# Mixture-of-experts pairs: the gate and up products run three pairs ahead of the down product, and TensorE's loop edge moves

### What does this kernel compute?

```python
def _clamped_swiglu(x, wg, wu, wd):
    g = jnp.clip(x @ wg.T, -ALPHA, ALPHA)
    u = jnp.clip(x @ wu.T, -ALPHA, ALPHA)
    return jax.nn.silu(g) * u @ wd.T

def _L0_ffn_ref(hidden, ...):                    # E = 32 experts, K = 4, I = 128, D = 256
    scores = jnp.sqrt(jax.nn.softplus(flat @ router_w.T))
    _, idx = jax.lax.top_k(scores + expert_bias, K)
    topv = jnp.take_along_axis(scores, idx, axis=1)
    topv = topv / (topv.sum(axis=-1, keepdims=True) + 1e-20)
    ...
    out = sum over experts of probs[:, e] * _clamped_swiglu(flat, gate_w[e], up_w[e], down_w[e])
    return out + _clamped_swiglu(flat, shared_gate_w, shared_up_w, shared_down_w)

x = x + 0.5 * _L0_ffn_ref(_layernorm(x), ...)
x = x + _L0_attn_ref(_layernorm(x), ...)
x = x + 0.5 * _L0_ffn_ref(_layernorm(x), ...)
```

### Which lines change?

Gate and up of a pair now come three pairs ahead of its down product instead of two. TensorE's round ends behind gate and up: the down product of a pair is the first instruction of the next step. The clipped gate and up (`guc`) have four buffers instead of two, the down product four PSUM banks (5, 6, 7, 1) instead of two, and the turned rows one bank (0) instead of two. Gate and up wait for the clip of the pair that used their bank. VectorE does clip, gate, add instead of clip, add, gate. At the front three gate and up products come before the first transpose of hid, with matmuls of `warm` in fours; at the end three shared down products lie between the last pairs' transposes and down products, in the order 0, 2, 1, 3, where one did before.

```diff
--- before.py
+++ after.py
@@ -28,6 +28,8 @@
 
 NPAIR = ST + E - 1
 YRING = 4
+LEAD = 3
+Y_BANKS = (5, 6, 7, 1)
 XRING = 4
 POOL_TILES = 2
 UNROLL = 8
@@ -35,10 +37,10 @@
 GROUP_DONE = 16 * 2 * (GROUP // PIECE)
 PEELED = 4
 TURN_ROUNDS = (ST - 4 - PEELED) // UNROLL
-ROUNDS = (NPAIR - 3 - PEELED) // UNROLL
-
-assert UNROLL == GROUP and PEELED + 2 + UNROLL <= 2 * GROUP and GROUP * (TURN_ROUNDS + 1) == E
-assert TURN_ROUNDS * UNROLL == ST - 4 - PEELED and ROUNDS * UNROLL == NPAIR - 3 - PEELED
+ROUNDS = (NPAIR - LEAD - PEELED) // UNROLL
+
+assert UNROLL % 4 == 0 and PEELED % 4 == 0 and UNROLL == GROUP and PEELED + LEAD + UNROLL <= 2 * GROUP and GROUP * (TURN_ROUNDS + 1) == E
+assert TURN_ROUNDS * UNROLL == ST - 4 - PEELED and ROUNDS * UNROLL == NPAIR - LEAD - PEELED
 HID = 4 * D
 KH = HID // P
 HALF = T // 2
@@ -56,6 +58,7 @@
 DVE_SUMS = tuple(tuple(t for t in range(NT) if t not in pools) for pools in POOL_SUMS)
 OUT_ORDER = (0, 1, 2, 4, 3, 6, 5, 7)
 KEY_BANKS = (6, 7, 0, 1)
+SHARED_ORDER = (0, 2, 1, 3)
 NVEC = 10
 G1, B1, G2, B2, TMF, MK, MV, MR, CMK, CMR = range(NVEC)
 LOG1P_DEG = 11
@@ -167,10 +170,11 @@
         cursor[0] = D
         xsT_all = cut(ST, KD, P)
         xsT = cut(2, KD, P)
-        guc = cut(2, 2 * I)
+        guc = cut(4, 2 * I)
         sg = cut(2, I)
         hid = cut(2, I)
         hidT = cut(2, P)
+        assert cursor[0] <= 12288 - XRING * D
         xs_start = cursor[0] = 12288 - XRING * D
         xs = cut(XRING, D)
         xs_end = cursor[0]
@@ -515,11 +519,12 @@
                 invert(1, k_inverted)
 
 
-                def turn_x(s, r, loaded):
+                def turn_x(r, loaded, kept):
 
                     pe.wait_ge(xs_in[r], loaded)
+                    pe.wait_ge(xsT_kept, kept)
                     for k in range(KD):
-                        mm = pe.transpose(bank[s % 2][:, k * P:(k + 1) * P], xs[:, r, k * P:(k + 1) * P], ident[:])
+                        mm = pe.transpose(bank[0][:, k * P:(k + 1) * P], xs[:, r, k * P:(k + 1) * P], ident[:])
                     mm.then_inc(xs_turned, 1)
 
                 def nth(s):
@@ -533,9 +538,9 @@
 
                 def gate_up(j, u, e):
 
-                    due = pe.lower_val(j + (base + 1))
+                    due = pe.lower_val(j + (f * (NPAIR + 1) + 1))
                     for k in range(KD):
-                        mm = pe.matmul(bank[2 + u][:, 0:2 * I], xsT[:, u, k, :], w_gu[:, bass.ds(e, 1), k, :],
+                        mm = pe.matmul(bank[2 + u % 2][:, 0:2 * I], xsT[:, u % 2, k, :], w_gu[:, bass.ds(e, 1), k, :],
                                        start=(k == 0), stop=(k == KD - 1))
                         if k == 0:
 
@@ -544,23 +549,26 @@
 
                 def turn_hid(j, u):
                     pe.wait_ge(hid_ready, j + (base + 1))
-                    pe.transpose(bank[4][:, 0:P], hid[:, u, :], ident[:]).then_inc(hid_turned, 1)
+                    pe.transpose(bank[4][:, 0:P], hid[:, u % 2, :], ident[:]).then_inc(hid_turned, 1)
 
                 def down(j, u, e):
 
                     due = pe.lower_val(j + (base + 1))
-                    pe.matmul(bank[5 + u][:, 0:D], hidT[:, u, :], w_d[:, bass.ds(e, 1), :], start=True, stop=True) \
+                    pe.matmul(bank[Y_BANKS[u % 4]][:, 0:D], hidT[:, u % 2, :], w_d[:, bass.ds(e, 1), :], start=True, stop=True) \
                         .wait_op(hidT_copied, due, "sem-ge").then_inc(y_done, 1)
 
-                def pairs(at, count, turn):
-
-                    e = experts_of(at, count + 4)
+                def pairs(at, count, turn, first=False):
+
+                    e = experts_of(at + 1, count + 4)
                     for v in range(count):
-                        turn_hid(at + v, v % 2)
+                        if not first or v:
+                            down(at + (v - 1), v + 3, e[v])
+                        turn_hid(at + v, v)
                         if turn is not None:
-                            turn_x(v, v % XRING, turn + 16 * (v // XRING))
-                        gate_up(at + (v + 2), v % 2, e[4 + v])
-                        down(at + v, v % 2, e[2 + v])
+                            turn_x(v % XRING, turn + 16 * (v // XRING), at + (f * ST + v + 4))
+
+                        pe.wait_ge(clipped, at + (base + v + 2))
+                        gate_up(at + (v + LEAD), v + LEAD, e[v + 1 + LEAD])
 
                 def shared_down(f, b):
 
@@ -574,37 +582,33 @@
 
                     pe.wait_ge(experts_in, 2 * GROUP_DONE)
                 pe.wait_ge(pairs_ready, f + 1)
-                e = experts_of(0, 4)
+                e = experts_of(2, LEAD)
 
                 pe.wait_ge(sh_clipped, 2 * (f + 1))
                 warm(16)
-                for s in range(2):
-                    turn_x(s, s, nth(s))
-                for j in range(2):
-                    gate_up(j, j, e[2 + j])
-
-                    pe.wait_ge(xsT_kept, f * ST + j + 1)
-                    turn_x(2 + j, 2 + j, nth(2 + j))
-                    warm(8)
-                pairs(0, PEELED, nth(4))
+                for s in range(4):
+                    turn_x(s, nth(s), f * ST + s)
+                    if s == 3:
+
+                        pe.wait_ge(clipped, base + 1)
+                    if s != 1:
+                        gate_up(max(s - 1, 0), max(s - 1, 0), e[max(s - 1, 0)])
+                    warm(4)
+                pairs(0, PEELED, nth(4), True)
                 with pe.Fori(0, TURN_ROUNDS) as i:
 
                     pe.wait_ge(experts_in, i * GROUP_DONE + 2 * GROUP_DONE)
                     pairs(i * UNROLL + PEELED, UNROLL, i * (16 * UNROLL // XRING) + nth(4 + PEELED))
                 with pe.Fori(TURN_ROUNDS, ROUNDS) as i:
                     pairs(i * UNROLL + PEELED, UNROLL, None)
-                last = NPAIR - 1
-                e = experts_of(last - 2, 8)
-                turn_hid(last - 2, last % 2)
-                gate_up(last, last % 2, e[4])
-                down(last - 2, last % 2, e[2])
-                for j in range(last - 1, NPAIR):
-                    turn_hid(j, j % 2)
-                    if j < last:
-                        shared_down(f, 0)
-                    down(j, j % 2, e[j - last + 4])
-                for b in range(1, 4):
-                    shared_down(f, b)
+                rest = NPAIR - LEAD
+                e = experts_of(rest + 1, LEAD + 1)
+                down(rest - 1, rest - 1, e[0])
+                for n in range(LEAD):
+                    turn_hid(rest + n, rest + n)
+                    shared_down(f, SHARED_ORDER[n])
+                    down(rest + n, rest + n, e[n + 1])
+                shared_down(f, SHARED_ORDER[LEAD])
 
 
             def turn(n):
@@ -769,9 +773,9 @@
                     act.wait_ge(sh_clipped, 2 * f + half + 1)
                     nc.scalar.activation(sh_g[:, half, :], sh_g[:, half, :], ACT.Silu).then_inc(sh_silu, 1)
 
-                def keep_x(s, u):
+                def keep_x(s):
                     act.wait_ge(xs_turned, s + (f * ST + 1))
-                    nc.scalar.copy(xsT_all[:, bass.ds(s, 1)], bank[u][:, 0:D].rearrange("p (a k c) -> p a k c", a=1, k=KD)).then_inc(xsT_kept, 1)
+                    nc.scalar.copy(xsT_all[:, bass.ds(s, 1)], bank[0][:, 0:D].rearrange("p (a k c) -> p a k c", a=1, k=KD)).then_inc(xsT_kept, 1)
 
                 def tiles_of(at, count):
                     return nc.values_load_multi_w_load_instructions(
@@ -789,41 +793,46 @@
 
                 def silu(j, u):
                     act.wait_ge(clipped, j + (base + 1))
-                    nc.scalar.activation(sg[:, u, :], guc[:, u, 0:I], ACT.Silu).then_inc(silu_done, 1)
+                    nc.scalar.activation(sg[:, u % 2, :], guc[:, u, 0:I], ACT.Silu).then_inc(silu_done, 1)
 
                 def pairs(at, count, keep):
 
-                    t = tiles_of(at + 4, count)
+                    t = tiles_of(at + (2 + LEAD), count)
                     for v in range(count):
                         copy_hid(at + v, v % 2)
                         if keep:
-                            keep_x(at + (v + 4), v % 2)
-                        copy_x(at + (f * ST + v + 4) if keep else ST * (f + 1), (v + 1) % 2, t[v])
-                        silu(at + (v + 2), v % 2)
+                            keep_x(at + (v + 4))
+                        copy_x(at + (f * ST + v + 5) if keep else ST * (f + 1), (v + 1 + LEAD) % 2, t[v])
+                        silu(at + (v + 2), (v + 2) % 4)
 
 
                 act.wait_ge(sh_h_ready, 2 * (f + 1))
                 act.wait_ge(pairs_ready, f + 1)
-                t = tiles_of(0, 4)
+                t = tiles_of(1, 1 + LEAD)
 
                 act.wait_ge(xs_turned, f * ST + 1)
                 nc.scalar.copy(xsT[:, 0], bank[0][:, 0:D].rearrange("p (k c) -> p k c", k=KD)).then_inc(xsT_copied, 1)
-                keep_x(0, 0)
-                keep_x(1, 1)
+                keep_x(0)
+                keep_x(1)
+                copy_x(f * ST + 2, 1, t[1])
+                keep_x(2)
```

(57 more changed lines are left out.)

### What did one profiled run look like?

One profiled execution on the slowest core, in us unless ns is written; L12 is line 12 of the kernel. 1 busy time (PEld: TensorE's weight loads), 2 busy tenths in 40 slices (PEclk: granted clock), 3 DMA queues, 4 the chain that ended last, 5 costly groups with the idle time before them and its releaser, 6 DMA issues.

```text
span 459.6 us, 7847 instructions
## 1 busy us (share of the span) xinstructions
PE 383.4 (83%) x2244; PEld 300.2 (65%) x2245; DVE 303.2 (66%) x825; ACT 199.7 (43%) x586; POOL 185.8 (40%) x202
## 2 busy tenths in 40 slices
PE   6995999999999708887999999867899999999900
PEld 6685787887877507353568657736688887777700
DVE  5489466677777659977116506588566767777737
ACT  1305366665545215446523433224366665455321
POOL 4027655523666527451002000125755531666625
PEclk9897699999999958989899999987699999999965
DMA  7973386550222272000000100010222210222284
GB/s 251 404 284 119 88 287 212 165 177 34 82 85 86 81 272 93 1 1 0 0 0 1 46 0 1 1 47 0 81 83 74 82 50 13 88 83 81 92 324 145
DMA packets 19418, 46.14 MB, mean 100 GB/s; under 512 B 3648, under 2 KB 7872, under 8 KB 19392
## 3 DMA queue, kind: packets, MB, share of 16 engines
q1 hardware_dynamic: 13248, 29.03, 18.0%
q0 software_dynamic: 6144, 16.79, 11.2%
HBM read 34.27 MB, written 11.53 MB: 100 GB/s over the span
## 4 chain that ended last, share of the span: by engine, by line
PE 66%; DVE 16%; DMA 5%; issue 5%; POOL 5%; ACT 2%; SPq 0%; DVEq 0%; POOLq 0%; ACTq 0%
PE bank L538 25%; PE bank L552 12%; PE bank L653 6%; PE bank L660 5%; DVE x_tok L1173 4%; PE bank L632 4%; PE bank L547 4%; PE bank L522 3%; DMA arena<-y_rows 3%; POOL arena L372 3%; PE bank L434 3%; DVE arena L996 2%; DMA arena<-n_rows,x_row 1%; DVE arena L1197 1%; PE bank L455 1%
## 5 line engine op out<-in xcount | busy, mean ns | idle before, releaser
L538 PE MATMUL bank<-w_gu,arena 128*128 x504 | 133.6, 389 | 0.2 <-ACT arena L784 0.2
L538 PEld LDWEIGHTS bank<-w_gu,arena 128*128 128x128 f32 x504 | 87.6, 194 | 11.7 <-ACT arena L784 1.0
L389 POOL DMA_INDIRECT y_rows<-arena,y_row x64 | 62.3, 973 | 62.5 <-DVE arena L1131 59.7
L381 POOL DMA_INDIRECT arena<-n_rows,x_row x64 | 62.1, 971 | 45.1 <-PE bank L522 38.5
L1111 DVE TENSOR_SCALAR arena<-bank 128x256 f32<-128x256 f32 x126 | 53.5, 425 | 38.8 <-PE bank L538 36.7
L1131 DVE SCALAR_TENSOR_TENSOR arena<-arena,again,bank 128x256 f32 x126 | 60.5, 480 | 25.4 <-PE bank L552 24.1
L552 PE MATMUL bank<-w_d,arena 128*128 x252 | 75.4, 381 | 0.7 <-ACT arena L788 0.7
L792 ACT ACTIVATE arena<-arena 128x128 f32<-128x128 f32 x126 | 39.0, 310 | 75.4 <-DVE arena L1111 75.2
L434 PE MATMUL bank<-upper,ones 128*128 128x128 bf16 x506 | 38.1, 246 | 20.0 <-DVE var_eps L1191 15.0
L362 POOL TENSOR_TENSOR rstd<-var_eps,neg_half 128x4 f32<-128x4 f32 (+1 forms) x11 | 11.6, 1060 | 104.1 <-DVE var_eps L964 92.2
L552 PEld LDWEIGHTS bank<-w_d,arena 128*128 128x128 f32 x252 | 47.5, 190 | 8.5 <-ACT arena L788 2.2
(11 more groups left out here) (154 smaller groups left out, 481.9 us busy)
## 6 DMA issues: line engine op xcount, KB each, us to landing
w_gu<-in_wgu SPq DMA_DIRECT2D x16, 512.0 KB, 6.5
arena<-y_rows SPq DMA_DIRECT2D x16, 512.0 KB, 5.5
w_d<-in_wd SPq DMA_DIRECT2D x16, 256.0 KB, 7.4
n_rows<-n_tok SPq DMA_DIRECT2D x4, 512.0 KB, 5.9
w_sq<-in_wsq SPq DMA_DIRECT2D x5, 256.0 KB, 2.7
x_tok<-in_x SPq DMA_DIRECT2D x2, 512.0 KB, 4.1
arena<-n_rows,x_row POOLq DMA_INDIRECT x64, 2.8
w_key<-in_wkey SPq DMA_DIRECT2D x2, 512.0 KB, 3.7
```

Source lines behind the costliest of these rows:

```text
L381: nc.gpsimd.indirect_dma_start(out=xs[:, s % XRING, :], out_offset=None, in_=n_dram, in_offset=bass.IndirectOffsetOnAxis(ap=x_row[:, s:s + ...
L389: nc.gpsimd.indirect_dma_start(out=y_dram, out_offset=bass.IndirectOffsetOnAxis(ap=y_row[:, s:s + 1], axis=0), in_=y_all[:, s, :], in_offs ...
L538: mm = pe.matmul(bank[2 + u][:, 0:2 * I], xsT[:, u, k, :], w_gu[:, bass.ds(e, 1), k, :], start=(k == 0), stop=(k == KD - 1))
```

### How long did it take before?

| | |
|---|---|
| time before, median of 3 runs | 462.4 us (461.94 to 462.88) |
| the profiled execution: its own time, its span | 461.38 us, 459.6 us |
| PE (TensorE matmul) busy | 383.4 us, 83% |
| DVE (VectorE) busy | 303.2 us, 66% |
| ACT (ScalarE) busy | 199.7 us, 43% |
| POOL (GpSimd) busy | 185.8 us, 40% |
| gate and up (L538) in the chain that ended last | 25% of the span |
| down product (L552) in that chain | 12% of the span |
| "issue" in that chain | 5% of the span |

### What was expected?

TensorE was taken to bound both expert loops, their steps unchanged; per mixture 4.2 us saved at edges plus 0.5 at the front less 1.1 in the drain, net 3.6, 7.2 for both: 455.3 us, between 452.5 and 460.5.

### Faster or slower?

The kernel now needs 9.5% more time.

The changed kernel takes 504.71 us (median; 504.00 to 509.54) where the kernel before takes 462.17 us: a ratio of 1.0945, 95% interval 1.0872 to 1.1018. It is slower by 42 us; 7 us less had been forecast.

The account below looks back on a forecast made before the run.

Parts of the forecast that it names:

- the time from the sequencer's passing the last product to the round's first instruction: At a round's edge: about 1.8 us from the end of the copy the sequencer waits on, before and after the change.
- The strongest way to the other side: At the edges: gate and up cannot all be queued, 1.1 to 1.4 us lost each, about 466 us; chance of slower 0.12.
- 7.2 us were to be saved: Whole kernel: net saving over both mixtures, 3.6 us for each.
- The way an edge shrinks: Edge without turning: sequencer passes gate and up once x's copy ends, they cover its delay; 0.4 us lost, 1.11 before.
- the edges lose: Eight edges of a mixture: 2 us lost in all instead of about 6.2, so 4.2 us saved.
- the edges between the rounds with turning: Edges with turning: 0.2 us lost each instead of 0.80, as the step there is longer.
- the front of the mixture: Start of a mixture: the third gate and up ahead fills about 0.5 us of waiting.
- 3.6 us earlier: Each mixture: net saving of 3.6 us from edges and front, less the drain's delay.
- the loss in the drain: End of a mixture: two more shared products before the last down product, less some waiting, 1.1 us later.

### Why was the prediction wrong?

**Main cause of the measured outcome.** The change also moved the first word of every register load in the pair loops, from a multiple of four words to one word beyond it: TensorE reads `experts_of(at + 1, ...)` where it read `experts_of(at, ...)`, VectorE `tiles_of(at + 1, ...)`, ScalarE `tiles_of(at + 5, ...)` where it read `at + 4`. Twelve words then take 2.88 us instead of 0.85 on TensorE, and eight take 1.76 us instead of 0.55 on ScalarE. The changed kernel with its tables moved by three words, so that the loads start on a multiple of four words (16 bytes) again, took 454.74 us instead of 504.71; the kernel before with its tables moved by one word took 510.43 us instead of 461.98. The cause is shown in both directions, 50 and 48 us.

**Where the 50 us lie.** Between the changed kernel and the one with its tables moved by three words, TensorE's idle time ahead of the down product, which opens each round, is 33.9 against 3.0 us, that ahead of the transpose of hid (the gated product) 3.5 against 0.1, and TensorE's busy time 393.3 against 378.8 us for the same matmuls: 30.9 + 3.4 + 14.5 = 48.8 of the 49.7 us between the spans. The last term is the granted clock: over the two expert loops its mean is 0.93 in the changed kernel (48 to 182 and 344 to 482 us) and 0.98 in the other (48 to 157 and 320 to 430 us). Behind a gap of 2.39 us the changed kernel's trace shows TensorE at half speed, 1.2 GHz, for the next stretch (columns: stretch, us, busy, granted clock, DMA share, GB/s):

```profile
79.80:82.80 3.00, 3.00 (x9) 0.50 0.00 0
83.00:93.00 10.00, 10.00 (x56) 1.00 0.47 138
```

Not every gap does this. The changed kernel's rounds have 14 such gaps, of 2.0 to 2.8 us; at or soon behind eight of them the clock is 0.50, and behind the other six, one of 2.83 us among them, it stays at 1.00. With the tables moved by three words TensorE stands still for 0.24 us at a round's edge without turning and for at most 0.5 us at any edge, and the clock stays at 1.00 through the rounds.

**The step that failed.** The prediction took the time from the sequencer's passing the last product to the round's first instruction, 1.8 us by the trace before, as a constant that moves with a round's edge, the place where every engine branches and loads the numbers of the next eight pairs. It is not: it holds that load, and the load had a price that hung on its first word. TensorE's load (duration in ns, three times the same as it is one load), first at the edge without turning from which the 1.8 us were read, then at such an edge of the changed kernel:

```profile
L530 PEldq TENSOR_LOAD <-e_tab x1: 1049/1049/1049, 114.3 to 114.3; - x1
L535 PEldq TENSOR_LOAD <-e_tab x1: 3478/3478/3478, 125.6 to 125.6; - x1
```

In the changed kernel the 1.8 us became 4.50 us, from the end of x's copy (ScalarE's copy of the turned rows that gate and up read) at 124.72 to the down product at 129.22, and the load is 2.43 us of the 2.7 that were added. The forecast never priced the load, so the changed index counted for nothing; of what it called the constant, the load was more than half. The strongest way to the other side that it named, that TensorE cannot queue all of gate and up and the edge starts only with their last weight load, is not what happened: at the changed kernel's edge the matmuls of gate and up run from 125.36 to 126.39 us and their weight loads until 125.98, and the load behind them already starts at 125.56, so the sequencer does run ahead.

**What held.** With the loads repaired by moving the tables three words, the change itself came out close to the forecast, 454.74 us against 455.3 (by its own sum 462.4 - 7.2 = 455.2): 7.2 us were to be saved. The way an edge shrinks held: at one of the repaired kernel's edges x's copy ended at 123.20 us and the down product of the next round began 1.91 us later, where 1.8 was assumed; the edge without turning lost 0.51 us where 0.4 was forecast and 1.11 was lost before. That the time came so near is in part luck, as the terms below show.

**What was off in size, and cancelled.** In the first mixture of the repaired kernel the edges lose about 3.3 us in all, by the starts of gate and up in its chain, where 2 was forecast; counted in the same way the kernel before loses 6.4, where the prediction had 6.2: about 3.1 saved instead of 4.2. The miss is largest at the edges between the rounds with turning, which lose 0.68 and 0.59 us (from 73.22 to 75.53 and from 86.91 to 89.13 us, less the step of 1.63) where 0.2 was forecast. At the front of the mixture the fourth gate and up starts at 55.10 us instead of 56.63; less the down product and transpose that are now put off (0.54 us) this is 1.0 us gained, where 0.5 was forecast. The last scatter of this mixture starts landing at 153.79 instead of 157.38 us, 3.6 us earlier, as forecast; what is left for the loss in the drain, the work behind the last round, is 3.1 + 1.0 - 3.6 = 0.5 us instead of 1.1. The drain's figure is only what remains, it was not measured by itself.

**Two pages of the Trainium skill beside it.** The Trainium skill, "Runtime: NRT & Kernel Launch" (Instruction fetch mechanics), puts a register load at about 200 ns a register even in bulk. By the Terms on that page of the Trainium skill these are registers loaded from HBM, while this kernel's loads read a table in SBUF, so the figures can only be set side by side. The loads that start off 16 bytes come near it, 2876/12 = 240 and 1763/8 = 220 ns a word; those that start on 16 bytes take a third of it, 854/12 = 71 and 548/8 = 69 ns. The Trainium skill, "SBUF — State Buffer" (Specifications), gives SBUF lines of 16 bytes, which would fit four words taken at once; no run here shows that this is the reason, nor at which addresses the tables start.

### What carries over to other kernels?

When a change moves the index at which a loop loads numbers into registers, price the load itself: here it stood in the edge of every round on each of the three engines that did it. Fill the table so that each round's load starts on a multiple of four words (16 bytes); here a shift by three words, with two tables four words wider, turned a change that was 9% slower into one that is 1.45% faster. When "issue" grows at a loop's edge, look for the register load among the queue's instructions before blaming the order of the work.

### What did the runs show of the hardware that was not expected?

- A register load of 4-byte words that starts on 16 bytes of its table takes about 70 ns a word (12 in 854 ns, 8 in 548); one that starts one or two words beyond takes 220 to 240 ns a word (12 in 2876, 8 in 1763). TensorE, VectorE and ScalarE all show it.
- The number of words seems to matter too: in the changed kernel with its tables moved by three words, VectorE's load behind the last round takes three words from a multiple of four and needs 840 and 856 ns in the two mixtures, where the kernel before loads four words there in 358 and 360 ns. This was not varied by itself.
- TensorE's load of the next round starts while the matmuls ahead of it still run (125.56 us, with gate and up until 126.39), so a product in front of the edge hides part of it: with loads of 1.03 and 1.05 us the edge without turning loses 0.51 us behind gate and up and 1.11 us behind the down product.
- Gaps of 2.0 to 2.8 us at the edges were followed by granted clocks of 0.50 at eight of 14 edges; TensorE's slower matmuls were 14.5 us of the loss, which idle time alone does not show.
